# A two-layer gated transformer block: first tokens of FFN1 prepared in the attention's last quad, the last normalisation inside FFN1's first tile, new orders in FFN1 and the spline

**Trace summary.** The page is one execution under the profiler, slowest core; times in us unless marked ns, Lnnn a source line. Parts: engine busy times, 40 slices in busy tenths (PEclk is TensorE's granted clock), DMA queues, the critical chain, the costliest instruction groups (busy, mean ns, idle before and its releaser), DMA issues. The chain is left out here.

```text
span 1621.9 us, 20254 instructions
## 1 busy us (share of the span) xinstructions
PE 1314.6 (81%) x7472; PEld 658.5 (41%) x7496; DVE 1144.2 (71%) x1511; ACT 655.0 (40%) x1044; POOL 483.7 (30%) x359
## 2 busy tenths in 40 slices
PE   5499996475968989882788893879999999999996
PEld 3278775322434444441222220334444444444443
DVE  5567778674758778965577763587777777777764
ACT  3445664264434544422665442233333333333322
POOL 0032432376535556531657885000000000000000
PEclk8789997568989999995899897899999999999998
DMA  8312231265152332215010022200000000000000
GB/s 299 119 56 63 92 105 53 89 215 162 39 156 70 106 124 80 103 67 179 1 40 20 21 72 80 109 1 13 6 6 6 6 6 6 6 6 13 6 7 13
DMA packets 59568, 106.42 MB, mean 66 GB/s; under 512 B 10847, under 2 KB 21751, under 8 KB 59372
## 3 DMA queue, kind: packets, MB, share of 16 engines
q1 hardware_dynamic: 58220, 101.34, 19.2%
q0 software_dynamic: 1280, 4.20, 0.9%
HBM read 73.47 MB, written 27.66 MB: 62 GB/s over the span
## 5 line engine op out<-in xcount | busy, mean ns | idle before, releaser
L2372 PE MATMUL HG<-W1H,XT 128*128 128x512 f16 x512 | 166.3, 386 | 27.3 <-ACT XT L2333 20.7
L1650 PE MATMUL FD<-W0D,HH 128*128 128x512 f16 x512 | 160.6, 397 | 14.2 <-DMA W0D<-down_weights,IDX 11.6
L2372 PE MATMUL HU<-W1H,XT 128*128 128x512 f16 x512 | 162.7, 379 | 0.0
L2400 PE MATMUL HD<-W1H,HT 128*128 128x512 f16 x512 | 155.1, 379 | 0.0
L1573 POOL TENSOR_TENSOR HL<-HM,HH 128x512 f16<-128x512 f32 x64 | 92.2, 1440 | 80.7 <-ACT HH L1602 80.4
L1644 PE MATMUL FG<-F,W0G 97*128 97x512 f16 x324 | 84.6, 395 | 34.7 <-ACT SG L1600 20.4
L2187 DVE TENSOR_REDUCE NQ<-A_M 128x2 f32<-128x1024 f32 x60 | 73.4, 1223 | 53.1 <-PE A_M L2028 52.8
L2477 DVE SCALAR_TENSOR_TENSOR H<-HU,DS,SG 128x512 f32<-128x512 f32 x64 | 48.0, 750 | 86.8 <-ACT SG L2341 84.9
L2341 ACT ACTIVATE SG<-HG,DS 128x512 f32<-128x512 f32 x64 | 43.9, 686 | 159.7 <-PE HU L2372 159.7
L335 ACT ACTIVATE DD<-E,TM 128x128 f32<-128x128 f32 x256 | 72.7, 369 | 69.7 <-PE E L431 68.0
L1650 PE MATMUL FD<-W0D,HL 128*128 128x512 f16 x256 | 100.6, 393 | 0.0
(11 more groups left out here) (354 smaller groups left out, 2879.5 us busy)
## 6 DMA issues: line engine op xcount, KB each, us to landing
VALP<-in_ffn_weights_dram SPq DMA_DIRECT2D x24, 512.0 KB, 4.2
VALQ<-in_ffn_weights_dram SPq DMA_DIRECT2D x24, 512.0 KB, 3.8
quantised_weights<-QQ SPq DMA_DIRECT2D x24, 512.0 KB, 2.8
X<-in_x_dram SPq DMA_DIRECT2D x8, 1024.0 KB, 6.3
CTX<-in_ctx_dram SPq DMA_DIRECT2D x6, 1024.0 KB, 6.8
W1H<-quantised_weights SPq DMA_DIRECT2D x3, 2048.0 KB, 12.7
W1L<-quantised_weights SPq DMA_DIRECT2D x3, 2048.0 KB, 17.5
F<-features_kept SPq DMA_DIRECT2D x16, 288.0 KB
```

Source lines behind the costliest of these rows:

```text
L1650: last = pe.matmul(DN[c][:, :], lhs[:, i, c * P:(c + 1) * P], W2[:, i, part, :], start=(i == 0 and n == 0), stop=(i == KI - 1 and n == 2))
L2372: ins = pe.matmul(bank[:, :], lhs, rhs, start=(i == 0), stop=(i == len(terms) - 1))
L2400: ins = pe.matmul(DN[0][:, :], HT[:, q, lp, k, :], W[:, 2, i * D:(i + 1) * D], start=(i == 0 and lp == 0 and W is WH), stop=(i == KI - 1 a ...
```

**Starting point.**

| | before |
|---|---|
| median of 3 runs | 1626.62 us (1621.80 to 1626.96) |
| profiled execution | 1623.66 us, its span 1621.9 us |
| TensorE (PE) busy | 1314.6 us, 81% |
| VectorE (DVE) busy | 1144.2 us, 71% |
| ScalarE (ACT) busy | 655.0 us, 40% |
| GpSimd (POOL) busy | 483.7 us, 30% |
| granted TensorE clock, mean | 0.906 |

**Task.**

```python
def attention(q, k, v):                       # layer 1, on (4, 512, 512), 8 heads
    qh, kh, vh = (t.reshape(32, 64, 512) for t in (q, k, v))
    attn = softmax(einsum('bct,bcs->bts', qh / sqrt(64), kh / sqrt(64)), axis=-1)
    return einsum('bts,bcs->bct', attn, vh).reshape(q.shape)
...
def mx(t):                                    # blocks of 32: divide by max|t|/448, round to fp8 e4m3, multiply back
    ...
def ffn(x2d, gate_w, up_w, down_w):           # layer 1, gate_w and up_w (2048, 512), down_w (512, 2048)
    h = silu(mx(x2d) @ mx(gate_w).T) * (mx(x2d) @ mx(up_w).T)
    return mx(h) @ mx(down_w).T
...
x = x + tanh(g_xattn[0]) * mlstm(layernorm(x), ctx, ctx, ...)
x = x + tanh(g_ffn[0]) * spline_ffn(layernorm(x), ...)
x = x + tanh(g_xattn[1]) * attention(layernorm(x), ctx, ctx)
x = x + tanh(g_ffn[1]) * ffn(layernorm(x), ...)
```

**Modification.** The last two rounds of the attention's normalisation leave its block: helpers of a class `Normaliser` are called in FFN1's first tile. Preparing a tile of tokens becomes the class `Tokens`; tile 0 is prepared, turned and copied in the attention's last quad. FFN1 keeps two XT buffers, turns the next tile's tokens between the last gate and the last up product, turns the hidden values in two halves around the first gate and up products, and runs its loop two tiles at a time. V, M and HQ take the room of attention tiles. Half of one weight load moves into the attention. In the spline the elements' transposes move ahead of the units, and the moments from unit 7 to unit 3. The methods of `Normaliser` (`spread`, `residual`, `sums`, `inverse_sums`, `normalise`) and `deviation`, `high`, `moments` of `Tokens` have the bodies of the old local functions.

```diff
-FEATURE_UNITS = (2, 4, 7)
+MOMENT_UNIT = 3
...
+            features.high(act, 0, range(0, KD), T)
...
-                if u == FEATURE_UNITS[0]:
-                    features.high(act, 0, range(0, 2), T)
-                if u == FEATURE_UNITS[1]:
-                    features.high(act, 0, range(2, 4), T)
-                if u == FEATURE_UNITS[2]:
+                if u == MOMENT_UNIT:
...
+            features.transposes(pe, 0, range(0, 2), T)
+            features.transposes(pe, 0, range(2, 4), T)
...
+                if u == MOMENT_UNIT - 1:
                     pe.wait_ge(features.cm_loaded, 16)
                     features.moments(pe, 0, T)
...
+                if j == 6:
+                    features.low(v, 0, range(0, 2), T)
...
+            features.low(v, 0, range(2, 4), T)
...
+class Normaliser:
...
+class Tokens:
...
+    def turned(self, act, tt, par, bank):
+        act.wait_ge(self.xt_ready, tt + 1)
+        self.nc.scalar.copy(self.XT[par][:, :, :, :], bank).then_inc(self.xt_taken, 1)
+
+    def turn(self, pe, tt, bank):
+        pe.wait_ge(self.xl_ready, tt + 1)
+        pe.wait_ge(self.xh_ready, tt + 1)
+        for part in range(2):
+            for k in range(KD):
+                ins = pe.transpose(bank[:, part, k, :], self.XQ[:, part, k * P:(k + 1) * P], self.idh)
+        ins.then_inc(self.xt_ready, 1)
+
+    def prepare(self, v, tt):
...
+        parts = quantise(v, own, XN, XV, XM, XI[:, :], XA[:, :], D // BLK)
+        next(parts)
+        yield
+        for _ in parts:
+            pass
+        v.sem_inc(self.xv_ready, 1)
+        v.wait_ge(self.xh_ready, tt + 1)
+        v.tensor_tensor(self.XQ[:, 1, :], XV, self.XQ[:, 0, :], ALU.subtract).then_inc(self.xl_ready, 1)
+        own.done()
...
-                if g:
-                    spread(g - 1)
+                if 0 < g < QUADS - 1:
+                    norm.spread(sp, g - 1)
                 if g == 5:
                     sp.wait_ge(kl_ready, B)
                     sp.wait_ge(vt_turned, NC * B)
                     sp.wait_ge(ql_ready, B)
                     weights(1, 0)
-            spread(QUADS - 1)
+                if g == 6:
+                    sp.wait_ge(p_ready, 3 * NC * NC)
+                    sp.dma_start(WL1[:, 1, 0:RUNS // 2].rearrange("p (q c) -> p q c", c=QT),
+                                 store[QTILES:QTILES + QTILES // 2, 1].rearrange("q p c -> p q c")).then_inc(half_loaded, 16)
             sp.wait_ge(w_loaded, 16 * 3)
+            sp.wait_ge(half_loaded, 16)
...
-            for c in range(2 * QUADS - 5, 2 * QUADS):
-                residual(c)
...
+                if g == QUADS - 1:
+                    if step == 0:
+                        tokens.deviation(act, 0)
+                    if step == 4:
+                        tokens.high(act, 0)
+                    if step == 6:
+                        tokens.turned(act, 0, 0, TX)
...
-            sums(QUADS - 1)
...
+                if not more and step == 5:
+                    pe.wait_ge(mb_ready, QUADS)
+                    tokens.turn(pe, 0, TX)
...
+                    if g == QUADS - 1:
+                        if i == 0:
+                            v.wait_ge(x_added, 1)
+                            tokens.moments(v, 0)
+                            first = tokens.prepare(v, 0)
+                            next(first)
+                        if i == 4:
+                            for _ in first:
+                                pass
...
-            for q in range(2):
-                normalise(QUADS - 2, q)
-            inverse_sums(QUADS - 1)
-            for q in range(2):
-                normalise(QUADS - 1, q)
-            v.wait_ge(x_added, 2 * QUADS)
...
+    V, M = (norm.SS[:, i, :, :].rearrange("p a s -> p (a s)") for i in range(2))
+    HQ = norm.OS[:, 0:4, :].rearrange("p a s -> p (a s)").bitcast(F16).rearrange("p (a f) -> p a f", a=2)
...
+            sp.dma_start(WL[:, 1, RUNS // 2:RUNS].rearrange("p (q c) -> p q c", c=QT),
+                         store[QTILES + QTILES // 2:2 * QTILES, 1].rearrange("q p c -> p q c")).then_inc(up_loaded, 16)
+            norm.spread(sp, QUADS - 2)
+            norm.spread(sp, QUADS - 1)
+            for part, W in enumerate((WH, WL)):
+                sp.dma_start(W[:, 2, :].rearrange("p (q c) -> p q c", c=QT),
+                             store[2 * QTILES:3 * QTILES, part].rearrange("q p c -> p q c")).then_inc(down_loaded, 16)
             with sp.Fori(0, TILES) as tt:
                 sp.wait_ge(x_added, tt + 2)
-                sp.sem_inc(passed_sp, 1)
+                sp.sem_inc(passed, 1)
                 sp.dma_start(orr[:, ds(tt, 1), :], X[:, ds(tt, 1), :]).then_inc(stored, 16)
             sp.wait_ge(stored, 16 * TILES)
 
+        @block.gpsimd
+        def _(pool):
+            for c in range(2 * QUADS - 5, 2 * QUADS):
+                norm.residual(pool, c)
...
+            def hidden(n, qs):
+                for q in qs:
+                    act.wait_ge(ht_ready, n * 4 + q + 1)
+                    nc.scalar.copy(HT[:, q, :, :, :], T[q % 2][:, :, :, :]).then_inc(ht_taken, 1)
+
+            def stage(tt, par=0, gate_up=True, quant=True, down=True, more=True):
                 def silu(i):
                     if gate_up:
                         act.wait_ge(gu_ready, tt * IC + i + 1)
                         act.wait_ge(h_ready, tt * IC + i + 1)
                         nc.scalar.activation(SG[:, i % 2, :], G[i % 2][:, :], ACT.Silu, scale=DS[:, 0:1]).then_inc(sg_ready, 1)
 
+                if down:
+                    hidden(tt - 2, (0, 1))
+                if gate_up and more:
+                    tokens.deviation(act, tt + 1)
                 silu(0)
                 if down:
-                    for q in range(4):
-                        act.wait_ge(ht_ready, (tt - 2) * 4 + q + 1)
-                        nc.scalar.copy(HT[:, q, :, :, :], T[q % 2][:, :, :, :]).then_inc(ht_taken, 1)
+                    hidden(tt - 2, (2, 3))
                 if quant:
                     act.wait_ge(hv_ready, tt)
                     nc.scalar.copy(HQ[:, 0, :], V[:, :]).then_inc(hh_ready, 1)
                 silu(1)
                 if gate_up and more:
-                    prepare(tt + 1)
+                    tokens.high(act, tt + 1)
                 silu(2)
+                if gate_up and more:
+                    tokens.turned(act, tt + 1, 1 - par, T[0][:, :, :, :])
                 silu(3)
 
             act.wait_ge(ds_ready, N_DS)
-            deviation(0)
-            prepare(0)
             stage(0, quant=False, down=False)
-            stage(1, down=False)
-            with act.Fori(2, TILES - 1) as tt:
+            stage(1, 1, down=False)
+            with act.Fori(2, TILES - 2, 2) as tt:
                 stage(tt)
-            stage(TILES - 1, more=False)
+                stage(tt + 1, 1)
+            stage(TILES - 2)
...
+            def gate_up_products(tt, par, i, t):
+                if t == 0:
+                    pe.wait_ge(h_ready, tt * IC + i + 1)
+                terms = [(k, lp, W) for W, lp in ((WH, 0), (WH, 1), (WL, 0)) for k in range(KD)]
+                for n, (k, lp, W) in enumerate(terms):
+                    if t and (k, W) == (KD // 2, WL):
+                        pe.wait_ge(up_loaded, 16)
+                    ins = pe.matmul((G, U)[t][i % 2][:, :], XT[par][:, lp, k, :],
+                                    W[:, t, k * INTER + i * 512:k * INTER + (i + 1) * 512],
+                                    start=(n == 0), stop=(n == len(terms) - 1))
+                if t:
+                    ins.then_inc(gu_ready, 1)
+
+            def turn_hidden(n, qs):
                 pe.wait_ge(hl_ready, n + 1)
-                for q in range(4):
+                for q in qs:
                     if q >= 2:
                         pe.wait_ge(ht_taken, n * 4 + q - 1)
                     for part in range(2):
@@ -2391,36 +2487,46 @@
                             at = q * 512 + k * P
                             ins = pe.transpose(T[q % 2][:, part, k, :], HQ[:, part, at:at + P], idh)
                     ins.then_inc(ht_ready, 1)
+
+            def down_products(n):
+                pe.wait_ge(down_loaded, 32)
                 pe.wait_ge(x_added, n + 1)
                 for q in range(4):
                     pe.wait_ge(ht_taken, n * 4 + q + 1)
                     for k in range(4):
                         for lp, W in ((0, WH), (0, WL), (1, WH)):
                             i = 4 * q + k
-                            ins = pe.matmul(DN[0][:, :], HT[:, q, lp, k, :], W[:, 2, i * D:(i + 1) * D],
+                            ins = pe.matmul(DN[:, :], HT[:, q, lp, k, :], W[:, 2, i * D:(i + 1) * D],
                                             start=(i == 0 and lp == 0 and W is WH), stop=(i == KI - 1 and lp == 1))
                 ins.then_inc(dn_ready, 1)
 
-            def stage(tt, gate_up=True, down=True):
+            def stage(tt, par=0, gate_up=True, down=True, more=True, tail=False):
```

(145 more changed lines are left out.)

186 lines of the change are left out of this document (74 added, 112 removed).

**Estimate beforehand.** TensorE was taken to bound FFN1's repeated stage, with two holes where it waits for ScalarE's copies. From 1626.6 us, 31 (stages), 28 (entry) and 3 (spline) were subtracted to give 1565 us, within 1548 to 1582.

**After the run.** New time over old: 0.9616, so faster.

The changed kernel takes 1562.07 us (median of 4 runs, 1555.75 to 1567.43) against 1624.21 us of the kernel before (4 runs, 1621.68 to 1626.96). The ratio is 0.9616 with a 95% interval of 0.9572 to 0.9659, or 62 us less. Lines of the changed kernel and of the experiments (L with a number) are counted in their own files.

What follows compares the result with a forecast made beforehand.

Steps and rivals of the forecast that it cites:

- the repeated stage of FFN1: FFN1's loop: copies put behind matmuls shorten the stage from 36.23 to 34.0 us; fourteen stages save 31 us.
- the entry into FFN1: From the attention's end into FFN1: idle time goes, less costs in the last quad and normalisation; 26 to 30 us gained.
- the spline: Spline phase: one moments block of 5.77 us remains, two stalls of transposes before the units go; about 3 us.
- VectorE would stay inside the stage: FFN1's stage: VectorE, busy 28.17 of 36.23 us, has one to two microseconds of slack where its results are needed.
- the 40 transposes: FFN1's stage: the transposes take about 2.6 us, by the trace's 1.06 us for sixteen.
- waits between matmuls and transposes: FFN1's stage: small waits were included in the estimate of 34.0 us.
- 31 us of idle time: Between attention's last sums (988.90) and FFN1's first gate matmul (1020.00): 31 us go, matmuls starting about 0.5 us after attention.
- the last quad: Attention's last quad: pays about 3.5 us, as ScalarE changes its table twice and waits for the moments.
- the carried normalisation: FFN1's entry: it sits in front of VectorE's gating and behind a 1 MB load, costing perhaps 2 us.
- The second tile stays bound by VectorE: FFN1's stage 1: stays bound by VectorE's quantising, little changed.
- The other side: VectorE late, each FFN1 stage waiting 2 to 3 us more, entry's gain eaten: 1635 us; chance of slower 0.01.

**Why the prediction of 1565 us held, and which of its terms missed.**

The forecast was 1565 us in a range of 1548 to 1582; the kernel takes 1562.07 us. Two of its terms missed by about 10 us each, in opposite directions, and the total is as close as it is because they cancel.

The terms were 31 us from the repeated stage of FFN1, 28 us from the entry into FFN1 and 3 us from the spline. By the two traces they are 41, 17 and 7 us, less 9 us by which the unchanged code happened to run longer in the changed kernel's trace.

**The main cause.** TensorE bounds the repeated stage of FFN1, and the change moves ScalarE's copies of transposed tiles out of its way. The stage fell from 36.23 to 33.31 us, and 14 stages are 41 us, two thirds of the gain. With only that order put back, the stage was 36.23 us again and the kernel took 1599.44 us. The prediction had this mechanism right, and that VectorE would stay inside the stage (28.03 us of work in 33.31).

**The stage was mis-sized.** It was put at 34.0 us, a saving of 31 us. Two entries were too high: the 40 transposes, put at 2.6 us from a row of sixteen in 1.06 us, take 0.45 + 2 x 0.89 = 2.23 us in the chain, since each group overlaps the product next to it by the time of a row's tail; and 0.3 us was added for waits between matmuls and transposes, which are nil once no engine's result is late. Matmuls at 31.1 us plus 2.23 us are 33.3 us, the measured stage. The row's start-to-end time of a pipelined group is longer than the time it occupies the engine.

**The entry into FFN1 was overrated.** The entry is the stretch from the sixth of the attention's eight reciprocals, with the last quad of steps behind it, to the last up product of FFN1's second tile. It was to bring 26 to 30 us and brought 16.9 us (108.98 to 92.07). The forecast's own terms, 31 us of idle time less 3.5 us in the last quad and 2 us for the carried normalisation, give 25.5 us and not the 28 us that went into its sum. The other 8.6 us are in three steps.

- All of the 31 us between the last sums of exponentials and the first gate product was to go. 5.0 us stayed: TensorE's row sums and a reciprocal behind them end the phase 3 us after GpSimd's last sums, and the first gate product starts 1.84 us after the phase where 0.5 us was forecast. It waits behind a small VectorE operation (on 128x2) that takes 1.27 us beside a carried GpSimd addition; without the carried work that operation took 0.17 us and the product started 0.62 us after the phase.
- The last quad was to cost 3.5 us, for two table changes and one wait. Up to the last sums it costs 4.9 us (22.87 to 27.73 after the reciprocal), and up to the end of the phase 7.6 us: with the first tile prepared in FFN1 the stretch took 23.27 us instead of 30.88. The table changes were rightly seen, 3.0 us by the traces. Missing was that VectorE's work on the tokens runs beside GpSimd's additions, so that a product or sum takes 1.65 us instead of 0.69 and GpSimd's sums take 1.5 to 1.9 us more; that ScalarE, working in order, keeps the next exponential behind the copy that waits for VectorE (4.11 us); and that TensorE, after 3.27 us without work, gets a clock of 0.61 for the next 8.9 us. With the copy moved behind the last exponential the stretch was 27.78 us and the kernel took 1556.54 us. On balance the move of the first tokens into the quad brings nothing that can be measured: 1561.72 us without it.
- The carried normalisation was put at 2 us. FFN1's first two tiles, from the first gate product on, take 4.5 us more than before (54.83 to 59.35), and 7.2 us more from the start of the phase than with the last two rounds put back into the attention. Its spreads are issued one after the other only after the phase has begun (first results used at 1005.65 us, 6.85 us after the start), the moments and the first gating stand behind them in VectorE's queue, and later a reciprocal of 3.35 us stands before the rest of the second tile's tokens, for which TensorE waits 2.42 us and then runs the next up product in 4.29 us instead of 2.59. It is still a net gain: with the last two rounds put back into the attention the kernel took 1572.62 us, 10.6 us more, and its entry was 8.9 us longer.

**The second tile stays bound by VectorE.** That was right: the fourth gate product of the second tile waits for the gating behind the quantising in every trace (6.59 us of idle TensorE before, 6.90 us in the changed kernel), and in the changed kernel it then runs 4.91 us at a granted clock of 0.55.

**The spline** was put at 3 us and gave 6.6 us in its own phase (52.6 us against 59.2, and 59.40 with the old one put back). The estimate counted the transposes' stalls, and the trace has one of 3.53 us in VectorE's queue of units that is gone. It took the moments as unchanged. Their 16 matmuls took 5.77 us at a granted clock of 0.62 and held VectorE's units for 6.37 us; at their new place they take 4.51 us at 0.80 and hold them for 4.02 us. Why the clock is higher there wasn't tried. With the old spline put back the total rose by 3.5 us, within the spread of the runs, so how much of the 6.6 us arrives is open.

**The other side** (VectorE late in each stage and the entry's gain eaten by table changes and spreads, 1635 us) came only in its second half, and in part: with 28 us of work in a stage, VectorE's results were there when TensorE asked for them in the new order, while the entry kept 16.9 of 28 us.

**What to carry to other kernels.**

When one engine bounds a loop, list the holes in its chain of one round and ask of each whether a result must be used at once; products put between a transpose and its use (for the tokens with a second buffer, for the hidden values by turning them in two halves) took 2.9 us out of a 36.2 us stage, and each of the two moves brought what its own hole had shown. Work moved into an idle stretch of one engine isn't free: what it shares with a neighbour (here GpSimd beside VectorE) and the in-order queue of the engine that hands it on decide the price, so put the hand-over behind the work that must not wait. A wait of TensorE can be paid twice, by its length and by the slower clock behind it (here 2.42 us became 4.1). Measure every piece of a bundle: here one of the pieces cost what it saved.

**What the runs showed of the hardware that was not expected.**

- VectorE on operands in SBUF while GpSimd adds float32 tiles: 1.65 us instead of 0.69 for a product or sum of 128x512, 1.49 instead of 0.43 for an operation with one tensor; at 1.22 us the maxima over PSUM, in quads with the same GpSimd work, keep their time. The same operations at a moment without GpSimd work took 0.69 and 0.43 us. An operation of 0.17 us on 128x2 took 1.27 us when it began beside a GpSimd addition of 1.26 us, about the whole of it. GpSimd slows as well, from 2.50 to 3.13 us for two additions. The Trainium skill, page "GPSIMD Engine Reference", section "Specifications", says that GpSimd's SBUF interfaces are shared with VectorE, with contention for VectorE instructions that have two SBUF inputs or run in a mode with two ports. The trace agrees for those with two inputs; those with one tensor slow too, but no row shows in which mode they run.
- A change of ScalarE's function table takes 1.28 us here, and the next activation starts 0.01 to 0.02 us behind it. The Trainium skill, page "ScalarE: Activation LUTs", section "What ACT_TABLE_LOAD costs", gives 1283 ns for the load, which these rows show, and about 1380 ns more for a drain, which they don't: the copy ahead ends at 971.58 and the load begins at 971.59. The measurement decides.
- After 2.42 us without work TensorE's granted clock was 0.60 over the next 4.29 us, between the full 2.4 GHz and the 1.2 GHz of half speed: twelve matmuls and a few transposes' tails took 1.7 us more than at 1.00. This wait cost 4.1 us, nearly twice its length. With the first tile prepared in FFN1 the same wait was 1.48 us, and the up product behind it ran at its usual 2.59 us.
- Code that is the same in all eight traces varied by 8 us ahead of the spline and by 9 us from the start of FFN0 to the attention's first score product. Differences of a few microseconds had to be read from the stretch where the edit is, not from the totals.
